# Keys and values of a small attention layer taken from the product matrix of its normalized tokens, on eight cores

## What was changed

The tokens are normalized on ScalarE, from a scale and a shift that GpSimd makes, and split before they are transposed. TensorE forms the product matrix of the normalized tokens, 256 by 256, with a column of ones beside them, so that their sums come with it. The rows of the key weights and of the query weights times that matrix, dotted by VectorE with the transposed weights of keys, values and queries, give the column sums; the bias enters by short terms. Keys and values are not projected. Queries are projected piece by piece, and leave PSUM already scaled by `colc`. The split halves of pieces 2 and 3 are transposed after the first two pieces of queries are turned back. The four pieces of `x` are loaded first, EARLY goes from 4 to 3 and AHEAD from 5 to 4, and the tables of ScalarE are loaded once, at the start.

```diff
 O0, O1, T0, T1 = 4, 5, 6, 7
 RING = 4
-EARLY = 4
-AHEAD = 5
+EARLY = 3
+AHEAD = 4
+GA = D + 2
 SLOTS = 4
...
-            load_piece(0)
-            load_piece(1)
+            for p in range(2 * NG):
+                load_piece(p)
             load_projection(K)
-            sp.wait_ge(x_loaded[0], 16)
             load_projection(Q)
+            load_projection(V)
             sp.dma_start(bq[:], bqkv).then_inc(S["consts"], 16)
-            load_piece(2)
-            load_projection(V)
-            load_piece(3)
-            for step in range(RING):
+            load_step(0)
+            for step in range(1, RING):
                 load_step(step)
             sp.dma_start(mask[:], mask_in).then_inc(S["late_consts"], 16)
...
+            def front_halves(F):
+                for part in range(2):
+                    for k in range(KC):
+                        for t in range(PT):
+                            last = pe.transpose(chunks_of(halves_bank(F, part))[:, k, t * P:(t + 1) * P],
+                                                xg[:, F * PT + t, part, k * P:(k + 1) * P].bitcast(F32), ident[:])
+                last.then_inc(S["f_turned"], 1)
             def attention_turn(U):
-                if U > 0:
-                    pe.wait_ge(S["scaled_act"], U)
+                pe.wait_ge(S["scaled_act"], U + 1)
+                if U == 0:
+                    pe.wait_ge(S["scaled"], 1)
                 for k in range(KC):
-                    if U == 0:
-                        pe.wait_ge(S["scaled"], k + 1)
                     for t in range(PT):
...
+            def gram_high(p):
+                pe.wait_ge(S["a_hi"], p + 1)
+                for t in range(p * PT, (p + 1) * PT):
+                    for m in range(KC):
+                        pe.matmul(ps[:, m, 0:GA], xg[:, t, 0, m * P:(m + 1) * P], xg[:, t, 0, :],
+                                  start=t == 0, stop=False, skip_group_check=True)
+            def gram_low(p):
+                pe.wait_ge(S["a_lo"], p + 1)
+                for t in range(p * PT, (p + 1) * PT):
+                    for m in range(KC):
+                        cols = slice(m * P, (m + 1) * P)
+                        pe.matmul(ps[:, m, 0:GA], xg[:, t, 0, cols], xg[:, t, 1, :],
+                                  start=False, stop=False, skip_group_check=True)
+                        last = pe.matmul(ps[:, m, 0:GA], xg[:, t, 1, cols], xg[:, t, 0, :],
+                                         start=False, stop=t == NT - 1, skip_group_check=True)
+                if p == 2 * NG - 1:
+                    last.then_inc(S["gram"], 1)
+            def turn_weights(i):
+                pe.wait_ge(W_RAW[i], 16)
+                for m in range(KC):
+                    for k in range(KC):
+                        last = pe.transpose(chunks_of(weights_bank(i))[:, m, k * P:(k + 1) * P],
+                                            waraw[:, i, k, m * P:(m + 1) * P], ident[:])
+                last.then_inc(S["wt_turned"], 1)
+            def rows(i, m):
+                cols = slice(m * P, (m + 1) * P)
+                for k in range(KC):
+                    if (i, m) == (K, 0):
+                        pe.wait_ge(S["gm_lo"], k + 1)
+                    last = product(rows_of(i)[:, m, 0:GA], [(wah[:, i, k, cols], wal[:, i, k, cols],
+                                                             gramh[:, k, :], graml[:, k, :])],
+                                   start=k == 0, stop=k == KC - 1)
+                last.then_inc(S["rows"], 1)
+            def project(p):
+                w = slice(p % 2 * PW, (p % 2 + 1) * PW)
+                g = p // 2
+                for m in range(KC):
+                    cols = slice(m * P, (m + 1) * P)
+                    last = product(query_of(p, m),
+                                   [(wah[:, Q, k, cols], wal[:, Q, k, cols], xh[g][:, k, w], xl[g][:, k, w])
+                                    for k in range(KC)])
+                last.then_inc(S["proj"], 1)
...
             pe.wait_ge(S["idle_ready"], 1)
-            keep_clock(7, width=PW)
+            keep_clock(7, 3, width=PW)
             pe.wait_ge(S["ident_made"], 2)
+            pe.wait_ge(S["edge_ready"], 3)
             front(0)
-            keep_clock(2, width=PW)
+            gram_high(0)
+            keep_clock(1, 3, width=PW)
             front(1)
-            keep_clock(2, width=PW)
...
-                        pe.wait_ge(S["wa_lo"], split[i])
-                    else:
...
-            keep_clock(1)
+            gram_low(0)
+            gram_high(1)
+            gram_low(1)
+            turn_weights(K)
+            gram_high(2)
+            gram_low(2)
+            turn_weights(V)
+            gram_high(3)
+            turn_weights(Q)
+            gram_low(3)
+            pe.wait_ge(S["gm_hi"], 1)
+            pe.wait_ge(S["f_lo"], 2)
+            for m in range(KC):
+                for k in range(KC):
+                    last = pe.matmul(ps[:, T1, m:m + 1], waraw[:, V, k, m * P:(m + 1) * P], xsum[:, k:k + 1],
+                                     start=k == 0, stop=k == KC - 1)
+            last.then_inc(S["gram"], 1)
+            pe.wait_ge(S["wa_lo"], 1)
+            pe.wait_ge(S["wt_made"], 1)
+            rows(K, 0)
+            rows(K, 1)
+            pe.wait_ge(S["wa_lo"], 2)
+            rows(Q, 0)
+            rows(Q, 1)
+            pe.wait_ge(S["wt_made"], 3)
+            project(0)
+            pe.wait_ge(S["bias_row"], 4)
+            project(1)
+            attention_turn(0)
+            attention_turn(1)
+            pe.wait_ge(S["q_bias"], 2)
+            front_halves(2)
+            front_halves(3)
+            pe.wait_ge(S["f_lo"], 3)
+            project(2)
             pe.wait_ge(S["f_lo"], 4)
-            for U in range(2 * NG):
-                attention_turn(U)
-            keep_clock(5)
+            project(3)
+            attention_turn(2)
+            attention_turn(3)
+            keep_clock(2, 3)
             pe.wait_ge(S["u_added"], 1)
...
             mlp_pre(0, first, False, ((0, ""),))
             pe.wait_ge(S["u_added"], 2)
             front(FB + 1)
@@ -752,63 +854,79 @@
                 act.activation(wfh[:, step].rearrange("p m n c -> p (m n c)"),
                                weight[step % 2][:].rearrange("p m n c -> p (m n c)"), ACT.Copy).then_inc(S["dq_hi"], 1)
-            def projection_hi(i):
...
+            def normalize(p):
+                act.wait_ge(S["a_shift"], p + 1)
+                for t in range(PT):
+                    last = act.activation(normed(p)[:, t, :], x[:, p * PT + t, :], ACT.Identity,
+                                          scale=grstd[:, p, t:t + 1], bias=gshift[:, p, t:t + 1])
+                last.then_inc(S["f_xn"], 1)
...
+            def front_halves(F):
+                p = F % 4
+                act.wait_ge(S["f_turned"], F + 1)
+                for part, dst in ((0, xh), (1, xl)):
+                    last = act.activation(dst[p // 2][:, :, p % 2 * PW:(p % 2 + 1) * PW],
+                                          chunks_of(halves_bank(F, part)), ACT.Copy)
+                    if part == 0:
+                        last.then_inc(S["f_hi"], 1)
+                last.then_inc(S["f_lo"], 1)
+            def weights_turned(i, n):
+                act.wait_ge(S["wt_turned"], n)
+                act.activation(wt[:, i], chunks_of(weights_bank(i)), ACT.Copy).then_inc(S["wt_made"], 1)
+            def scale(p, m):
+                return act.activation(qT[:, m, p * PW:(p + 1) * PW], query_of(p, m), ACT.Identity,
+                                      scale=colc[:, m:m + 1], bias=colcb[:, m:m + 1])
...
+            for p in range(2 * NG):
+                normalize(p)
+                tokens_hi(p)
+            weights_turned(K, 1)
             front(0)
             front(1)
-            projection_hi(Q)
-            projection_hi(V)
-            act.wait_ge(S["consts"], 16)
-            keys(0, 0)
+            act.wait_ge(S["gram"], 1)
+            act.activation(xsum[:], ps[:, 0:2, D:D + 1].rearrange("p m c -> p (m c)"), ACT.Copy) \
+                .then_inc(S["gm_hi"], 1)
+            act.activation(gramh[:, 0, :], ps[:, 0, 0:GA], ACT.Copy).then_inc(S["gm_hi"], 1)
+            act.activation(gramh[:, 1, :], ps[:, 1, 0:GA], ACT.Copy).then_inc(S["gm_hi"], 1)
+            weights_turned(V, 2)
             pack(0)
-            queries(0, 0)
+            weights_turned(Q, 3)
+            act.wait_ge(S["b_made"], 4)
+            for m in range(KC):
+                act.wait_ge(S["dot"], 2 * (m + 1))
+                act.activation(biased[:, 0, m:m + 1], ps[:, 2 + m, D:D + 1], ACT.Identity,
+                               scale=btwice[:, 2 + m:3 + m], bias=bsquare[:, 2 + m:3 + m]).then_inc(S["bias_row"], 1)
+                act.activation(biased[:, 1, m:m + 1], ps[:, 2 + m, D:D + 1], ACT.Identity,
+                               scale=bq[:, 4 + m:5 + m], bias=bcross[:, m:m + 1]).then_inc(S["bias_row"], 1)
```

(205 more changed lines are left out.)

108 lines of the change are left out of this document (32 added, 76 removed).

## The computation

```python
def _L0_attn_ref(x, W, b):              # x: 4 x 1024 x 256, W: 256 x 768
    qkv = x @ W + b
    q, k, v = jnp.split(qkv, 3, axis=-1)
    qn = q / jnp.linalg.norm(q, axis=1, keepdims=True)
    kn = k / jnp.linalg.norm(k, axis=1, keepdims=True)
    kv = jnp.sum(kn * v, axis=1, keepdims=True)
    return qn * kv

x = x + _layernorm(_L0_attn_ref(_layernorm(x), W, b))
x = x + _layernorm(_L0_ffn_ref(_layernorm(x), ...))   # gelu MLP, 2048 wide, 4-bit weights with scales
x = x + _layernorm(_L1_attn_ref(...))                 # linear attention, 16 heads
x = x + _layernorm(_L1_ffn_ref(...))                  # mixture of 8 experts, 2 per token
```

## Baseline

| | |
|---|---|
| time, median of 3 runs | 260.29 us (260.1 to 287.69) |
| the profiled execution: its time, its span on the slowest core | 259.87 us, 257.9 us |
| spans of the 8 cores | 256.1 to 257.9 us |
| PE busy | 246.1 us (95%) |
| DVE, ACT, POOL busy | 179.1, 126.1, 95.0 us |
| first product of the first layer's projections begins | 9.79 us |
| first scaled query is turned back | 30.31 us |
| first product of the second layer begins | 39.17 us |
| PE busy from 30 to 40 us | 7.99 us |
| PE busy from 40 to 80 us | 40.0 us |

### Its profile

The page is one execution under the profiler, slowest core; times in us unless marked ns, Lnnn a source line. Parts: engine busy times, 40 slices in busy tenths (PEclk is TensorE's granted clock), DMA queues, the critical chain, the costliest instruction groups (busy, mean ns, idle before and its releaser), DMA issues.

```text
span 257.9 us, 4137 instructions; the slowest of 8 cores (256.1 to 257.9 us)
## 1 busy us (share of the span) xinstructions
PE 246.1 (95%) x1473; PEld 211.7 (82%) x1473; DVE 179.1 (69%) x412; ACT 126.1 (49%) x236; POOL 95.0 (37%) x126
## 2 busy tenths in 40 slices
PE   8999789999999999999999999999999879999992
PEld 6878549888888888888888888889888539999992
DVE  3799988988989865417786433458965687548765
ACT  1589922566455543433522434654344573566323
POOL 3258456686777740004392003602200251510003
PEclk9999999999999999999999999999999999999998
DMA  5964300133230015000000077000000000000002
GB/s 146 211 184 128 122 0 5 61 122 95 92 93 29 3 40 163 3 0 0 3 0 1 0 231 237 2 3 0 0 0 3 0 0 4 0 0 3 0 3 81
DMA packets 8387, 13.32 MB, mean 52 GB/s; under 512 B 1408, under 2 KB 7456, under 8 KB 8112
## 3 DMA queue, kind: packets, MB, share of 16 engines
q1 hardware_dynamic: 8368, 13.06, 17.4%
HBM read 12.53 MB, written 0.52 MB: 51 GB/s over the span
## 4 chain that ended last, share of the span: by engine, by line
PE 89%; DVE 5%; ACT 2%; issue 1%; POOL 0%; DVEq 0%; POOLq 0%
PE ps L363 27%; PE ps L365 26%; PE ps L364 26%; PE ps L373 5%; PE ps L379 2%; PE ps L647 1%; ACT qT L807 1%; PE ps L522 1%; PE ps L561 1%; POOL frstd L1622 0%; DVE ps L1128 0%; DVE x L1453 0%; PE ps L640 0%; PE ps L523 0%; DVE xn L1319 0%
## 5 line engine op out<-in xcount | busy, mean ns | idle before, releaser
L363 PE MATMUL ps<-xl,wfh 128*128 128x512 f32 (+1 forms) x136 | 52.4, 385 | 1.4 <-DVE xl L1000 1.4
L364 PE MATMUL ps<-xh,wfh 128*128 128x512 f32 (+1 forms) x136 | 51.8, 381 | 0.0
L365 PE MATMUL ps<-xh,wfl 128*128 128x512 f32 (+1 forms) x136 | 51.7, 380 | 0.0
L826 ACT ACTIVATE hh<-hid 128x512 fp32r<-128x512 f32 x32 | 20.2, 632 | 47.2 <-DVE hid L1170 47.2
L1176 DVE TENSOR_TENSOR hl<-hid,hh 128x512 fp32r<-128x512 f32 x32 | 27.2, 850 | 15.4 <-ACT hh L826 15.4
L365 PE MATMUL ps<-wfh,hl 128*128 128x256 f32 x128 | 36.2, 283 | 0.0
L364 PE MATMUL ps<-wfh,hh 128*128 128x256 f32 x128 | 36.2, 283 | 0.0
L363 PE MATMUL ps<-wfl,hh 128*128 128x256 f32 x128 | 36.0, 281 | 0.0
L1529 POOL TENSOR_TENSOR weight<-code,sc 128x384 f32<-128x384 fp8e4 x32 | 32.2, 1028 | 8.9 <-DVE code L1059 8.9
L1170 DVE TENSOR_TENSOR hid<-hid,ps 128x512 f32<-128x512 f32 x32 | 21.6, 676 | 19.6 <-PE ps L365 12.3
L363 PEld LDWEIGHTS ps<-xl,wfh 128*128 128x128 f32 x136 | 25.6, 188 | 6.0 <-DVE xl L1000 1.6
(11 more groups left out here) (211 smaller groups left out, 563.7 us busy)
## 6 DMA issues: line engine op xcount, KB each, us to landing
pk<-packed SPq DMA_DIRECT2D x16, 192.0 KB, 2.6
sc<-scales SPq DMA_DIRECT2D x16, 192.0 KB
w1raw<-w SPq DMA_DIRECT2D x1, 1408.0 KB, 7.4
w2raw<-w SPq DMA_DIRECT2D x1, 1408.0 KB, 12.4
x<-x_in SPq DMA_DIRECT2D x4, 256.0 KB, 4.6
wcraw<-wl SPq DMA_DIRECT2D x1, 1024.0 KB, 5.9
waraw<-wqkv SPq DMA_DIRECT2D x3, 256.0 KB, 4.8
out<-x SPq DMA_DIRECT2D x4, 128.0 KB, 2.1
```

The source lines that it names most:

```text
L363: pe.matmul(dst, ah, bl, start=start and k == 0, stop=False, skip_group_check=not group_check)
L364: pe.matmul(dst, ah, bh, start=False, stop=False, skip_group_check=not group_check)
L365: last = pe.matmul(dst, al, bh, start=False, stop=stop and k == n - 1, skip_group_check=not group_check)
L826: act.activation(hh[n % SLOTS][:], hid[par][:], ACT.Copy).then_inc(S["hid_hi"], 1)
```

## A guess before measuring

One serial stretch was taken as the bound where the change acts, with TensorE full from the MLP start on. Starting that 3.5 us earlier gave 260.3 - 3.5 = 256.8 us, range 253.4 to 260.0.

## Measured

New time over old: 1.0028, so close to no change.

The changed kernel takes 260.78 us (median of 15 runs, 260.58 to 261.93) against 260.28 us for the kernel before (15 runs). The ratio is 1.0028, with a 95% interval of 1.0014 to 1.0041: slightly slower, within 2%. The forecast was 256.8 us, with a range of 253.4 to 260.0 us.

What follows compares the result with a forecast made beforehand.

Steps and rivals of the forecast that it cites:

- TensorE is busy without a gap that matters, so the time after that should stay: From the first MLP matmul at 39.17 us on: TensorE stays full, so later time is unchanged; only the start moves.
- begun later and one fewer ahead: First MLP steps: late dequantized weights cost 5 us of waits, ending at 262 us; slower by over 2% given 0.06.
- a lower granted clock: Opening: TensorE idle, waiting for the constants and pieces 2 and 3, lowers its clock; no separate size or chance given.
- I put the first turn at about 24 us: First turn of scaled queries, before at 30.31 us: comes at about 24 us, 6 to 7 us earlier.
- The steps up to the product matrix: Opening: per-piece statistics, normalizing and splits feeding the product matrix add up to about 14 us.
- the dot products: Road to the column constants, after the matrix's split and rows (about 18 us): six products of about 0.6 us.
- about 44 extra transposes: TensorE's work in the opening: counted with 48, 24 and 48 products, some 18 us against 18 us of projections.
- The new tail: From the first turn to the MLP start: near 11 to 12 us, giving back half of the gain.
- ScalarE's third pack waits for the second dequantization: Reason for the longer tail: GpSimd starts that dequantization (1.72 us for one step) only after the first piece's norm.
- For the start, 3.5 us were forecast: MLP start: at about 35.7 us, 3.5 us earlier than before.

## Review

### Why the prediction was wrong

The main cause: the road to the column factors did get shorter and the second layer started 2.2 us earlier (36.38 against 38.58 us, means over the cores), but the stretch from there to its thirteenth down-projection (the product that ends a round) then took 3.7 us longer (63.5 against 59.8 us on the slowest cores, for the same 352 products at the full clock); the kernel took 260.78 us against 260.28. Most of that loss is the expansion of the 4-bit weights, which had lost its lead and stood in the way on VectorE and GpSimd. With four pieces of that expansion and two statistics put elsewhere, and not one instruction left out, 2.9 of the 3.7 us came back and the changed kernel took 257.84 us, 0.74% less than the kernel before (interval 0.53% to 0.95%).

- **"TensorE is busy without a gap that matters, so the time after that should stay": this is the step that failed.** The sum put the time behind the second layer's start at no change, and it grew by 3.7 us. TensorE has no gap there before the change because the weights are ready well ahead: GpSimd's multiplication of the fourth step ends at 28.20 us, 11 us before the second layer starts at 39.17. In the changed kernel three steps are multiplied by then, and the third ends at 36.37 us, 0.9 us before the start at 37.22. The kernel before and then the changed one:

```profile
26.48 1.72 POOL L1529 TENSOR_TENSOR weight<-code,sc 128x384 f32<-128x384 fp8e4 x2 [0.59 <-DVE code L1059]
...
34.67 1.70 POOL L1664 TENSOR_TENSOR weight<-code,sc 128x384 f32<-128x384 fp8e4 x2 [0.18 <-DVE code L1173]
```

  A full TensorE says that the others keep up now, not that they would with less lead.
- **The prediction had the right mechanism among its rivals.** It said that weight steps "begun later and one fewer ahead" could make the first rounds wait 5 us in all, for 262 us. Measured were 3.7 us and 260.78 us. This was left out of the sum, as a way to a slower run only. Its other way there, a lower granted clock, did not happen: the clock was 1.00 in every stretch read up to 100 us.
- **The loss has three parts.** Moving the multiplication of the fourth step on GpSimd ahead of the wait for the statistics of pieces 2 and 3 took 1.0 us out of the stretch between the first and the fourth down-projection (14.59 to 13.60 us). Moving three more pieces together, ScalarE's unpacking of the fourth step and VectorE's code of the fourth and low half of the second, took 0.8 us out of the stretch before the first down-projection (9.85 to 9.03 us); which of the three did it was not separated. Moving two statistics by one round took 1.1 us out of the rest (39.13 to 38.00 us).
- **The third part is a collision by parity.** VectorE makes the low half of every other step, in round n for step n + AHEAD - 1. With AHEAD 5 that was in odd rounds, and the statistics of rounds 8 and 10 fell on light ones. With AHEAD 4 both fell on the same rounds. The kernel before with the shorter lead alone (EARLY 3, AHEAD 4) spends 39.09 us from the fourth to the thirteenth down-projection where it spent 38.10, and is 0.78% slower. This part was no shortage of weights, but a full VectorE; the 0.83 us that TensorE waited at 49.48 us for a low half of GpSimd was a shortage.
- **"I put the first turn at about 24 us": nearly right, by luck.** It was 24.84 us on the slowest core, 5.5 us earlier than 30.31, but two errors cancel in it. The steps up to the product matrix were put at 14 us and its split and rows at 18; the last product of the matrix begins at 17.28 us and that of the rows at 21.56. And the dot products, put at six times 0.6 us behind the rows, start every 0.35 us and stand mostly beside them:

```profile
17.28 0.28 PE L465 MATMUL ps<-xg 128*128 128x258 f32 x1
...
20.07 0.42 DVE L1221 SCALAR_TENSOR_TENSOR spare<-ps,wt 128x256 f32<-128x256 f32 x1
...
20.45 0.42 DVE L1221 SCALAR_TENSOR_TENSOR spare<-ps,wt 128x256 f32<-128x256 f32 x1
...
21.56 0.28 PE L409 MATMUL ps<-gramh,wal 128*128 128x258 f32 x1
```

  Its "about 44 extra transposes" are too many as well: tokens and weights take 36 transposes in the changed kernel and 16 in the kernel before. The forecast time does not rest on that count.
- **The new tail "near 11 to 12 us", because "ScalarE's third pack waits for the second dequantization": the length nearly right (12.4 us), the reason wrong.** The pack waits for the first dequantization, which ended at 26.69 us, and began at 30.00 us without idle time before it:

```profile
30.00 0.55 ACT L849 ACTIVATE code<-pk 128x384 uint8<-128x384 int32 x1
```

  TensorE's own order was what held the start: the normalized piece was ready at 32.14 us, and its transposes came at 35.20, behind the turns of pieces 2 and 3 and two filler products, whose result nobody uses. With the two fillers alone taken out, the layer starts at 34.34 us in the mean and not at 36.38. For the start, 3.5 us were forecast and 2.2 measured, which is the smaller part of the miss.
- **That idle TensorE "lowers the granted clock": not in the changed kernel**, but it did so when the two fillers were taken out. On core 3 the clock was 0.76 between 34 and 36 us and 0.50, the 1.2 GHz level, between 36 and 38 us; in the three stretches of 2 us from 30 us on TensorE had been busy for 1.38, 1.09 and 1.41 us. Core 1 of the same execution had 1.32, 0.99 and 1.28 us there and kept the full clock, as one other core did; why those was not settled. On core 2 of the changed kernel it was 1.33, 2.00 and 0.73 us, at the full clock.

What stays open: with everything moved, the stretch from the start to the fourth down-projection is 22.6 us (9.03 + 13.61) and not 21.7 (8.82 + 12.92). About 0.4 of these 0.9 us is the third round, 4.65 to 4.72 us where it was 4.24; the kernel before with the shorter lead alone has 4.64 there. A lead of five steps in the new opening was not tried.

### What to carry to other kernels

When a bound engine's stage is shortened, list what the other engines did in its shadow, and count how much of that must now be done later, and beside what. In engines that take their work in a written order, put the work that waits for nothing ahead of the work that waits, and after changing a lead by one, look again at everything placed by the parity of the round. In this kernel an earlier start of the bound stage was a gain only as far as its inputs were also earlier.

### What was not expected of the hardware

In the changed kernel GpSimd was idle from 36.4 to 41.8 us. The multiplication of the fourth step had its input from 40.8 us on, but ran at 44.36 us, behind the updates written ahead of it. This agrees with what the Trainium skill says on the page "PSUM — Partial Sum Buffer", section "Engine vs sequencer instructions", that the queues of ScalarE, VectorE and GpSimd are strict first in, first out.

Some VectorE instructions took longer while GpSimd worked: in the changed kernel the same unpacking took 0.88 us beside a GpSimd instruction that ended at 33.84 us, and 0.20 us at 39.90 us, with GpSimd idle.

```profile
33.03 0.88 DVE L1162 TENSOR_SCALAR code<-code 128x96 uint32<-128x96 uint32 x1
...
39.90 0.20 DVE L1162 TENSOR_SCALAR code<-code 128x96 uint32<-128x96 uint32 x1
```

The Trainium skill has this on the page "SBUF — State Buffer", section "SBUF: two separate sides": VectorE in a mode that uses two ports, or with two inputs from SBUF against a GpSimd instruction that reads SBUF, and GpSimd take the pair of ports that they share for a whole instruction, and the other one waits. The trace agrees, as the slow one ends within 0.1 us of GpSimd's instruction (33.91 and 33.84 us). Not every VectorE instruction is held: two statistics took 0.74 us beside the same GpSimd instruction, and 0.76 us at 40.71 us with GpSimd idle. So expansion work moved beside GpSimd's can be dearer than its time alone.
